# Attention output: the turned output passes through a scores bank, ScalarE and GpSimd

### Which function is being tuned?

```python
# x: 16 x 512 x 128, 16 heads of 8, eight routed experts with two picked, two shared ones
xn = layernorm(x) * g + b
x1 = layernorm(xn) * ln_g + ln_b              # inside the attention
q, k, v = x1 @ Wq + bq, x1 @ Wk + bk, x1 @ Wv + bv
w = softmax(q k^T / sqrt(8), over the keys)   # per head, 512 x 512
out = x + w @ v + moe(xn)
```

### Which lines change?

The copied output is turned into a bank of the `ps_t` ring, at step 6 of a group, and no longer into a slot of `ps_s` at step 3. ScalarE copies that bank to `turned`; VectorE only inverts the sums there; GpSimd multiplies. The placing of the values goes from ScalarE to GpSimd. The numbering of the ring's uses changes with it.

```diff
-    OUT_STEP = 3
+    OUT_STEP = 6
...
+        turned = sb("turned", [P, 2, T], F32)
...
-        recip = sb("recip", [P, NB * GROUP, 2], F32)
+        recip = sb("recip", [P, 2, NB * GROUP, 2], F32)
...
-        PLACE_AT = (1, 13)
-        PER_T = GROUPS * (UNITS + 1)
+        PER_T = GROUPS * (UNITS + 1) + 2
...
-        PER_S = GROUPS * PAIRS + 2
...
+        def out_use(b, r, g):
+            if fixed(b) and b == B:
+                last, at = t_use(B - 1, B - 1, GROUPS - 1, UNITS - 1)
+                return last + 1, (at + 1) % BANKS
+            return t_index(b, r, g * UNITS + 2 * (OUT_STEP + 1) + (g + 1) + outs_so_far(b, g, 0))
+
+        def pair_use(b, g, k):
+            return (b * GROUPS + g) * PAIRS + k, k % SLOTS_S
...
+                if not (fixed(n) and n == 0):
+
+                    sp.wait_ge(v_placed, n)
...
-                pool.wait_ge(s_freed, out_use(n + 1, 0)[0] + 1)
+                pool.wait_ge(normalised, n * 2 + 2)
...
+            def place_values(n, par):
+                pool.wait_ge(v_loaded, n * 16 + 16)
+                if not (fixed(n) and n < 2):
+
+                    pool.wait_ge(pv_done, n * (2 * UNITS) - 2 * UNITS)
+                pool.tensor_tensor(v_one[:, par, :, :, PAIR_ROWS:PAIR_ROWS + DH],
+                                   v_in[:, :, :].rearrange("p n (h d) -> p n h d", d=DH),
+                                   ones[:, 0:DH].rearrange("p (a b d) -> p a b d", a=1, b=1).broadcast_to(
+                                       [P, NB, HEADS, DH]), ALU.mult).then_inc(v_placed, 1)
+
+            def normalise(n, par, i):
+
+                pool.wait_ge(recip_ready, n * 2 + (i + 1))
+                values = turned[:, i, :].rearrange("p (c r) -> p c r", r=ROWS)[:, :, 0:2 * PAIR_ROWS].rearrange(
+                    "p c (i r) -> p c i r", r=PAIR_ROWS)[:, :, :, 0:DH]
+                rb = recip[:, i].rearrange("p c (i o) -> p c i o", o=1).broadcast_to([P, NB * GROUP, 2, DH])
+                pool.tensor_tensor(attn[:, par, i].rearrange("p n j i d -> p (n j) i d"), values, rb,
+                                   ALU.mult).then_inc(normalised, 1)
...
+            place_values(0, 0)
...
+                    normalise(b - 1, 1 - par, 1)
                     add_up(b - 1, 1 - par)
+                if has_next(b):
+                    place_values(b + 1, 1 - par)
                 if prepares(b):
                     split_q(pool, b + 2, par)
                     split_k(pool, b + 2, par)
+                normalise(b, par, 0)
...
             gather(B - 1)
+            normalise(B - 1, (B - 1) % 2, 1)
             add_up(B - 1, (B - 1) % 2)
...
             def turn_output(use, at, pairs):
 
                 pe.wait_ge(oT_ready, pairs)
-                s_free(use)
-                turn_blocks(ps_s[:, at, 0, :], oT[:, :].rearrange("p (n q) -> p n q", q=P)).then_inc(s_filled, 1)
-
-            use = 0
+                t_free(use)
+                turn_blocks(ps_t[:, at, :], oT[:, :].rearrange("p (n q) -> p n q", q=P)).then_inc(t_filled, 1)
...
+                            turn_output(*out_use(b, r, g), b * 2 + g // 2)
...
-            def place_values(n, par):
-                act.wait_ge(v_loaded, n * 16 + 16)
-                act.activation(v_one[:, par, :, :, PAIR_ROWS:PAIR_ROWS + DH],
-                               v_in[:, :, :].rearrange("p n (h d) -> p n h d", d=DH), ACT.Copy).then_inc(v_placed, 1)
-
-            def make_shift(unit, at, par):
-                act.wait_ge(t_filled, unit + 1)
+            def make_shift(use, at, par):
+                act.wait_ge(t_filled, use + 1)
                 act.activation(shift[:, par, :], ps_t[0:UNITS, at, 0:P], ACT.Copy, scale=-1.0).then_inc(t_freed, 1)
 
             def read_output(b, g):
 
                 act.wait_ge(pv_done, b * (2 * UNITS) + (g + 2) * (2 * NB))
-                if not (fixed(b) and b == 0 and g == 0):
-
-                    act.wait_ge(recip_ready, b * 2 + g // 2)
                 act.activation(oT[:, :], ps_out[:, :], ACT.Copy).then_inc(oT_ready, 1)
 
-            place_values(0, 0)
+            def read_turned(use, at, n, i):
+                act.wait_ge(t_filled, use + 1)
+                if not (fixed(n) and n == 0):
+
+                    act.wait_ge(normalised, n * 2 + (i - 1))
+                act.activation(turned[:, i, :], ps_t[:, at, :], ACT.Copy).then_inc(t_freed, 1)
...
-                        if (g, k) == PLACE_AT and has_next(b):
-                            place_values(b + 1, 1 - par)
+                        if k == 2 * OUT_STEP + 1 and g == 2:
+                            read_turned(*out_use(b, r, g), b, 0)
+                        if k == 2 * OUT_STEP + 1 and g == 0 and not at_start(b):
+                            read_turned(*out_use(b, r, g), b - 1, 1)
...
-            def finish_output(use, at, n, g, par):
-
-                dve.wait_ge(s_filled, use + 1)
-                o = ps_s[:, at, 0, :].rearrange("p (c r) -> p c r", r=ROWS)
-                dve.reciprocal(recip[:, :, :], o[:, :, DH:2 * PAIR_ROWS:PAIR_ROWS]).then_inc(recip_ready, 1)
-                if not (fixed(n) and n < 2):
-
-                    dve.wait_ge(total_step, (n - 1) * TOTAL)
-                dve.wait_ge(recip_ready, n * 2 + (g // 2 + 1))
-                values = o[:, :, 0:2 * PAIR_ROWS].rearrange("p c (i r) -> p c i r", r=PAIR_ROWS)[:, :, :, 0:DH]
-                rb = recip[:, :, :].rearrange("p c (i o) -> p c i o", o=1).broadcast_to([P, NB * GROUP, 2, DH])
-                op = dve.tensor_tensor(attn[:, par, g // 2].rearrange("p n j i d -> p (n j) i d"), values, rb, ALU.mult)
-                op.then_inc(s_freed, 1)
+            def invert_sums(use, n, i):
+
+                dve.wait_ge(t_freed, use + 1)
+                sums = turned[:, i, :].rearrange("p (c r) -> p c r", r=ROWS)[:, :, DH:2 * PAIR_ROWS:PAIR_ROWS]
+                dve.reciprocal(recip[:, i], sums).then_inc(recip_ready, 1)
 
             for use in range(LEAD_S):
                 take_maxima(use, use % SLOTS_S, use // PAIRS, use % PAIRS)
 
             def body(b, r):
-                par = r % 2
                 for g in range(GROUPS):
                     for k in range(PAIRS):
                         if ahead(b, g):
-                            take_maxima(*s_use(b, "pair", g, k), g % 2, k)
-                        if 2 * k + LATE == 2 * OUT_STEP and g == 2:
-                            finish_output(*s_use(b, "out", g), b, 0, par)
-                        if 2 * k + LATE == 2 * OUT_STEP and g == 0 and not at_start(b):
-                            finish_output(*s_use(b, "out", g), b - 1, 2, 1 - par)
+                            take_maxima(*pair_use(b, g + 2, k), g % 2, k)
+                    if g == 2:
+                        invert_sums(out_use(b, r, g)[0], b, 0)
+                    if g == 0 and not at_start(b):
+                        invert_sums(out_use(b, r, g)[0], b - 1, 1)
 
             batches(dve, body)
-            dve.wait_ge(s_freed, LAST_OUT)
-            finish_output(*out_use(B, 0), B - 1, 2, (B - 1) % 2)
+            invert_sums(out_use(B, B, 0)[0], B - 1, 1)
```

More of the change, by code:

```diff
@@ L205, in attention_block @@
         env[k] for k in ("B", "T", "D", "NB", "DH", "HEADS", "GROUPS", "ROWS", "G_ALL"))
-    routed_dram, base_dram, ident, picks, slots, y_stored, TILES = (
-        env[k] for k in ("routed_dram", "base_dram", "ident", "picks", "slots", "y_stored", "TILES"))
+    routed_dram, base_dram, ident, picks, slots, y_stored, TILES, ones = (
+        env[k] for k in ("routed_dram", "base_dram", "ident", "picks", "slots", "y_stored", "TILES", "ones"))
     UNITS = GROUP * NB
@@ L261, in attention_block @@
         recip_ready = sem("recip_ready")
+        normalised = sem("normalised")
         TOTAL = TOP_K + 3
@@ L266, in attention_block @@
         TURN = 6
-        PLACE_AT = (1, 13)
-        PER_T = GROUPS * (UNITS + 1)
+        PER_T = GROUPS * (UNITS + 1) + 2
         LEAD_S = 2 * PAIRS
-        PER_S = GROUPS * PAIRS + 2
-        assert TURN * PER_T % BANKS == 0 and PER_S % SLOTS_S == 0 and (B - 4) % TURN == 0 and TURN % 2 == 0
+        assert TURN * PER_T % BANKS == 0 and PAIRS % SLOTS_S == 0 and (B - 4) % TURN == 0 and TURN % 2 == 0
         def fixed(v):
@@ L289, in ahead, with t_index, outs_so_far @@
             return not fixed(b) or b * GROUPS + g + 2 < G_ALL
+        def t_index(b, r, local):
+            off = local + (1 if fixed(b) and b == 0 else 0)
+            return b * PER_T + off, (r * PER_T + off) % BANKS
+        def outs_so_far(b, g, k):
+            first = 0 if fixed(b) and b == 0 else 1
+            past = 1 if k // 2 > OUT_STEP else 0
+            return (first * past, first, first + past, first + 1)[g]
         def t_use(b, r, g, k):
-            off = 1 + g * (UNITS + 1) + k + (1 if k // 2 > MAX_STEP and not at_end(b, g) else 0)
@@ L293, in t_use @@
-            return b * PER_T + off, (r * PER_T + off) % BANKS
+            maxima_past = g + (1 if k // 2 > MAX_STEP and not at_end(b, g) else 0)
```

(35 more changed lines are left out.)

### What did one profiled run look like?

One profiled execution on the slowest core, in us unless ns is written; L12 is line 12 of the kernel. 1 busy time (PEld: TensorE's weight loads), 2 busy tenths in 40 slices (PEclk: granted clock), 3 DMA queues, 4 the chain that ended last, 5 costly groups with the idle time before them and its releaser, 6 DMA issues.

```text
span 1121.3 us, 26361 instructions
## 1 busy us (share of the span) xinstructions
PE 1047.2 (93%) x8319; PEld 563.0 (50%) x8319; DVE 952.9 (85%) x1333; ACT 866.2 (77%) x1678; POOL 548.4 (49%) x579
## 2 busy tenths in 40 slices
PE   4489999997999999889999999999999999999997
PEld 2267777775778888633333333333333333333333
DVE  6868876555878788799999999999999999999992
ACT  4446566655777777559998989899888989988896
POOL 0467777504433333216644644654464366446532
PEclk9589999998999999969999999999999999999999
DMA  8125556555776666414543444354344445444420
GB/s 256 34 76 176 187 200 234 168 179 164 211 201 180 183 178 191 120 46 100 123 97 75 121 110 108 87 124 96 81 115 112 106 87 124 96 84 119 96 54 25
DMA packets 124434, 143.63 MB, mean 128 GB/s; under 512 B 12384, under 2 KB 78368, under 8 KB 124320
## 3 DMA queue, kind: packets, MB, share of 16 engines
q1 hardware_dynamic: 116128, 125.34, 42.5%
q0 software_dynamic: 8192, 16.79, 5.1%
HBM read 64.46 MB, written 43.55 MB: 96 GB/s over the span
## 4 chain that ended last, share of the span: by engine, by line
PE 43%; issue 5%; DVE 4%; ACT 3%; POOL 1%; DMA 1%; SPq 0%; ACTq 0%; POOLq 0%; DVEq 0%
PE ps_out L525 20%; PE ps_t L507 20%; DVE maxima L642 4%; PE ps_s L488 2%; ACT probs L621 2%; ACT oT L606 1%; PE ps_t L535 1%; PE ps_s L497 1%; POOL routed L425 1%; DMA v_in<-v_dram 1%; POOL total L448 0%; DMA routed<-routed_dram,slot_tile 0%; SPq L165 0%; ACTq L617 0%; POOL total L440 0%
## 5 line engine op out<-in xcount | busy, mean ns | idle before, releaser
L642 DVE TENSOR_REDUCE maxima<-ps_s 128x2 f32<-128x1024 f32 x512 | 587.8, 1217 | 13.8 <-PE ps_s L497 12.6
L621 ACT ACTIVATE probs<-ps_t 128x512 f32<-128x512 f32 x1024 | 539.1, 600 | 62.7 <-PE ps_t L507 52.0
L507 PE MATMUL ps_t<-q_stack,k_stack 32*128 32x512 f32 x1024 | 324.8, 499 | 1.8 <-ACT probs L621 1.3
L525 PE MATMUL ps_out<-probs,v_one 128*18 128x256 f32 x4096 | 322.7, 387 | 1.9 <-issue 1.9
L497 PE MATMUL ps_s<-k_stack,q_stack 32*128 32x512 f32 x1024 | 261.4, 508 | 7.1 <-DVE maxima L642 4.7
L507 PEld LDWEIGHTS ps_t<-q_stack,k_stack 32*128 32x128 f32 x1024 | 148.2, 183 | 230.1 <-issue 119.7
L1089 POOL DMA_INDIRECT slots_dram<-xn,slot_in x128 | 134.1, 1048 | 86.1 <-issue 43.1
L1580 POOL TENSOR_TENSOR t_w<-tile_w_raw,t_w 128x768 fp32r<-128x768 f32 x39 | 72.6, 1863 | 155.3 <-ACT t_w L1676 155.3
L425 POOL DMA_INDIRECT routed<-routed_dram,slot_tile x128 | 122.0, 953 | 36.5 <-issue 34.2
L525 PEld LDWEIGHTS ps_out<-probs,v_one 128*18 128x18 f32 x4096 | 69.2, 96 | 122.7 <-ACT probs L621 63.6
L497 PEld LDWEIGHTS ps_s<-k_stack,q_stack 32*128 32x128 f32 x1024 | 96.6, 186 | 15.4 <-DVE maxima L642 11.4
(11 more groups left out here) (170 smaller groups left out, 1503.6 us busy)
## 6 DMA issues: line engine op xcount, KB each, us to landing
k_stack<-k_terms SPq DMA_DIRECT2D x64, 256.0 KB, 3.8
q_stack<-q_terms SPq DMA_DIRECT2D x64, 256.0 KB, 4.4
tile_w_raw<-experts_dram SPq DMA_DIRECT2D x39, 384.0 KB, 3.3
tile_xt<-slots_dram SPq DMA_DIRECT2D x39, 256.0 KB, 3.8
routed_dram<-y_out SPq DMA_DIRECT2D x39, 256.0 KB, 3.3
xn<-x_dram SPq DMA_DIRECT2D x16, 256.0 KB, 5.3
scale_of<-scale_dram SPq DMA_DIRECT2D x16, 256.0 KB, 3.7
s_res<-x_dram SPq DMA_DIRECT2D x16, 256.0 KB, 3.0
```

The costliest lines, as they stand in the source:

```text
L507: pe.matmul(ps_t[:, at, :], k_stack[rows, g, m * P:(m + 1) * P], q_stack[rows, g, :], start=True, stop=True, tile_position=(j * ROWS, 0)). ...
L525: mm = pe.matmul(ps_out[j * ROWS:j * ROWS + 2 * PAIR_ROWS, cols], v_one[:, par, m, g * GROUP + j, c0:c0 + 2 * PAIR_ROWS], probs[:, m, j, c ...
L621: act.activation(probs[:, m, j, :], ps_t[:, at, :], ACT.Exp).then_inc(t_freed, 1)
L642: dve.tensor_reduce(maxima[:, par, j * NB + n:(j + 1) * NB + n + 1:NB], ps_s[:, at], AX_X, ALU.max).then_inc(s_freed, 1)
```

### How long did it take before?

| what | value |
|---|---|
| median of three runs | 1123.04 us (1122.21 to 1123.73) |
| the profiled execution | 1123.24 us, its span 1121.3 us |
| TensorE, VectorE, ScalarE, GpSimd busy, whole span | 93%, 85%, 77%, 49% |
| TensorE, VectorE, ScalarE, GpSimd busy, 800 to 960 us (of 160) | 156.34, 155.91, 144.03, 83.89 us |
| instructions of VectorE in that stretch | 148 |
| ScalarE's placing of the values (line 593), one | 671 ns |
| ScalarE's shift (line 598), one | 250 ns |
| GpSimd's adding of attention to the total (line 448), one of four in a batch | 456 ns |
| VectorE idle for the plain scores, 480 to 1100 us | 12.4 us in 40 waits |
| ScalarE idle for the turned scores, 480 to 1100 us | 51.3 us in 124 waits |

### What was expected?

VectorE was taken to bound the attention; a steady gain of 0.65 us a batch, 10 us in all, and an end 5.5 us longer gave 1123.0 - 10 + 5.5 = 1118.5 us, 8 times in 10 between 1110 and 1127 us.

### Did it help?

Slower: a run takes 0.81% more time than it did.

The changed kernel took 1132.67 us (median of 4 runs, 1131.98 to 1135.2) against 1123.38 us (4 runs): a ratio of 1.0081, 95% interval 1.0061 to 1.0101, so 9 us slower. The two profiled executions have spans of 1130.1 and 1121.3 us.

A forecast was written before the change was run, and what follows sets the result against it.

The forecast's parts named there:

- -10 us in the steady batches: Steady batches: a net gain of 0.65 us a batch, 10 us in all.
- VectorE bounds the attention, so its multiply of 0.424 us pays in full, about 13 us in all: VectorE, twice a batch: removing the multiply saves 0.85 us a batch, about 13 us over 15.5 batches.
- Some 0.25 us more idle in each even group, since ScalarE has 9.9 us of work there: Even groups: ScalarE's 9.9 us against VectorE's 9.54 us adds some 0.25 us idle each, 0.5 us a batch.
- the rival that the prediction named: ScalarE's even groups, copy in the turned-score ring, delay TensorE and VectorE by the multiply's cost: 1128 us; chance of slower 0.22.
- The vanished placing makes part of it good: ScalarE: losing 0.67 us of placing a batch partly makes good the 0.5 us a batch of added idle time.
- the room that the prediction gave it: GpSimd, busy about half the time, has room for a placing and two multiplies.
- The later step spares TensorE its wait for the copy: TensorE's turning of the output: the later step spares it the wait for the copy; no size given.
- The end gets 5.5 us longer: Last batch: multiply ahead of routed weightings and additions 4.65 us, ScalarE copy 0.6, slower multiply about 0.2: 5.5 us.

### Why was the prediction wrong?

The forecast was 1118.5 us, from -10 us in the steady batches and +5.5 us at the end; measured were 1132.7 us, outside the range, and the profiles show +3.4 us in the steady stretch and +5.6 us at the end.

**"VectorE bounds the attention, so its multiply of 0.424 us pays in full, about 13 us in all": wrong, and this is the step that failed.** VectorE was busy 155.91 of 160 us, but with the multiply left out of the kernel before and nothing else taken out, the time was 1123.5 us against 1123.2 us, and the half batches of the loop kept their 19.35 and 19.6 us. The idle time ahead of the next maxima grew from 0.20 to 0.66 us instead. The multiply stood in a hole of TensorE: at step 3 that engine turned the maxima, waited for ScalarE's copy and turned the output, 2.46 us from one pair of plain scores to the next, where VectorE needs 1.15 us a pair. With two slots of plain scores VectorE has at most one more pair in store when such a hole begins. TensorE was busy still longer than VectorE, 156.34 of 160 us, with the clock at 1.00, the 2.4 GHz level; and the chain of work that ended last, followed from 840 to 1000 us in the kernel before, is TensorE's for 88% and touches VectorE nowhere. That TensorE set the pace there is a reading of the trace, since the ends of matmuls are modelled, but the experiments agree with it.

The Trainium skill, Perfetto Trace Analysis, Identifying the Most-Contended Engine, takes the engine of highest occupancy as the one to optimize first and doesn't judge TensorE by its matmul time; by that rule VectorE came first (85% of the span, TensorE's weight loads 50%), and the run without the multiply shows that here its occupancy was no measure of what less of its work would bring. The next section there, Optimization Strategy, says that a gap which keeps repeating "can mean there isn't enough SBUF/PSUM for the next tile to be allocated"; VectorE's gaps of about 0.28, 0.18 and 0.46 us in the half batches of the changed kernel could be such gaps, but no run tried a third slot.

**"Some 0.25 us more idle in each even group, since ScalarE has 9.9 us of work there": right on idle time, wrong on its cause and size.** In the changed kernel VectorE idles 0.92 us in the half batch shown, after 0.20 us before. It isn't ScalarE's new copy: shortened from 0.61 to 0.23 us it left the time at 1132.3 us, and together with the inversion moved into the idle time at 1132.7 us. So the rival that the prediction named, with ScalarE's new copy holding up TensorE and a time of 1128 us, isn't what happened either. What does show up is TensorE's turning, now at step 6 by itself, where it leaves 1.83 us between two plain pairs: with a quarter of the turning the idle time of 0.46 us was gone, the half batches 19.34 us in place of 19.50, the steady stretch 7.7 us shorter and the time 1126.3 us. About 2 of these 7.7 us lie in the two half batches where the loop ends, which differ by as much between kernels in no order.

**"The vanished placing makes part of it good": right.** Moved to GpSimd alone it took 2.5 us off the kernel before (1120.7 against 1123.2 us, a gain that is hardly clear of the noise) and 3.5 us off its steady stretch, where one half batch in two went from 19.6 to 19.35 us. The rest of the change therefore cost about 6.9 us there by the traces. GpSimd had the room that the prediction gave it: it was busy 95.79 of 160 us, after 83.89.

**"The later step spares TensorE its wait for the copy": wrong in part.** The wait moved from the turning (0.29 us) to the values behind it (0.21 us), which begin a new sum in the bank that is being copied. The later step was the better of the two for this bank: with the turning back at step 3 and all else as changed, the kernel took 1140.0 us, since TensorE then waits 0.70 us for ScalarE to empty a bank of turned scores.

**"The end gets 5.5 us longer": right in size, incomplete in cause.** From the last copy of the output to the end it was 12.3 us after 6.7 us. The forecast put all of it down to the weighting and adding behind the last multiply, ScalarE's copy and the slower multiply. But putting the weighting and adding ahead of the last multiply again didn't shorten the kernel (1134.6 us). The gather of the last rows began 24 us later than before, at 1108.59 us, behind the multiply of the half batch before it, so there was little to weigh earlier; and what the order did bring was outweighed by a stop of GpSimd of 2.81 us at that place, told of below. With that gather put ahead again as well, the end was 7.4 us, and the kernel took 1128.9 us; the same kernel had the inversion moved, which did nothing in the steady stretch.

The main cause, then: the work taken from VectorE was free (1123.5 us without it, 1123.2 us with it), so nothing paid for what was added. Of the 9 us, about 5 us are GpSimd's order in the last batch, which holds back the last gather (4.9 us came back in the trace with it). The other 3.4 us are the steady stretch: 3.5 us gained by the placing less 6.9 us lost by the output's new way through the ring of turned scores. In the middle of the loop the two all but cancel, 19.50 us a half batch after a mean of 19.5; the loss is left standing mainly in the batches ahead of and behind the loop (0.9 and 1.4 us) and where the loop ends (0.7 us, within what kernels differ by there). For the 6.9 us TensorE's turning is the one lever that was seen to move the time, while shortening ScalarE's copy and moving VectorE's inversion moved nothing. Why the turning, which TensorE did before as well, costs more in the ring and outside the stretch in which VectorE finished an output is argued from the timelines, not isolated, and stays open: the turning at step 6 into a slot of the plain scores was not tried.

### What carries over to other kernels?

Before work is taken from a busy engine, look at what stands around it, and whether the chain that ended last passes through that engine at all: a short operation behind a gap of the producer is paid by that gap, and leaving it out once, in the old kernel, prices it for the cost of one run. Where engines are coupled by rings of two or three slots, look at the time between two fillings of a slot, and not at the shares of busy time. And where a loop's work is reordered for the steady state, walk through the last pass by itself: an operation that waits, put ahead of an independent gather, holds the gather back where nothing can hide it.

### What did the runs show of the hardware?

In the changed kernel with the last sums put ahead of the last multiply, GpSimd stood still for 2.81 us between two operations of its own (1121.27 to 1124.08 us) with no semaphore named as the cause. The DMA queues moved one packet from 1121.3 to 1124.1 us, and it was an instruction packet:

```profile
DMA packets 1, 0.01 MB, mean 3 GB/s; under 512 B 0, under 2 KB 0, under 8 KB 0
...
q14 instruction: 1, 0.01, 0.7%
```

The same operation followed its predecessor after 0.17 us in the changed kernel. With the gather put ahead as well, GpSimd stood still for 2.57 us ahead of the same operation (1110.62 to 1113.19 us), again with no semaphore named and one instruction packet in that time, but there it had time in hand. That the engine waited for its program is inferred from these packets, and not shown by an experiment. The 2.81 us lay on the path to the end and are more than what that kernel lost there against the changed one (13.7 against 12.3 us). The Trainium skill, Runtime: NRT & Kernel Launch, Instruction fetch mechanics, says that instructions are brought in blocks through a DMA queue of the engine's own and that this is mostly hidden; the packets agree with the first, and the 2.81 us would be a case in which it was not hidden.

Where the loop of batches ends, near 1037 us, TensorE stood still for 1.88 us in the kernel before and for 1.41 us in the changed one, and its granted clock from 1040 to 1045 us was then 0.74 and 0.50, 0.50 being the 1.2 GHz level; from 1050 us on it was 1.00 again in both. With a quarter of the turning it stood still for 1.66 us there and the clock stayed at 1.00.

GpSimd's multiply of 128x256 took 641 ns where VectorE's took 424 ns, and beside it VectorE's maxima kept their duration (1216 and 1217 ns): no contention between the two was seen.
